# A two-dimensional spectral convolution on one core: weight preparation in parts, tail sums moved to TensorE, constants and zeros moved in time

## The diff under test

It does five things. (1) The preparation of a group's first-layer weights, ten VectorE instructions in a row after one unit of the middle, becomes one instruction after each of ten units. (2) Constants that VectorE prepared before the head are prepared between the head's units; PREPARED, the count of such steps, becomes 19. (3) TensorE awaits only `fw` at its start and no longer `iw`; `iw` has a third part, the second one negated. (4) In the tail TensorE makes sums and differences over w itself, as two accumulating matmuls for each tile; ScalarE copies two tiles, VectorE combines the forms, and GpSimd does nothing. (5) The zeros of the edge tiles of `sin` are loaded ahead of the waits for the scratch data; those of unit 0 before the head.

```diff
-WEIGHTS_FROM, WEIGHTS_AT = 3, 55
+WEIGHTS_FROM, WEIGHTS_AT, WEIGHT_PARTS = 3, 53, 10
@@ SyncE
+            def load_blank(u):
+                for b in range(2):
+                    if special(2 * u.first + b):
+                        for e in range(2):
+                            tiles = sin[:, u.first % SIN_SLOTS, e, b]
+                            for t, rows in enumerate((slice(65 - e, HALF), slice(0, 65 - e))):
+                                sp.dma_start(tiles[rows, t], blank[rows]).then_inc(sin_edge[u.slot], DMA)
             def load_sin(u):
                 slot = u.first % SIN_SLOTS
                 if u.first >= SIN_SLOTS:
                     sp.wait_ge(ih_out, u.count(2, 2 - 2 * SIN_SLOTS))
+                if u.first and not paired(u.first):
+                    load_blank(u)
...
-                        sp.dma_start(tiles[0][sin_rows], blank[sin_rows]).then_inc(sin_edge[u.slot], DMA)
-                        sp.dma_start(tiles[1][cos_rows], blank[cos_rows]).then_inc(sin_edge[u.slot], DMA)
...
-            sp.dma_start(iw[:, :, :, :], inv_w).then_inc(wconst_in, DMA)
+            sp.dma_start(iw[:, :, :, :], inv_w).then_inc(hconst_in, DMA)
+            load_blank(Index(0))
@@ TensorE
             def inv_alone(j):
-                for tile in range(4):
-                    inv_tile(j, tile)
-
-            pe.wait_ge(wconst_in, 2 * DMA)
+                pe.wait_ge(v_in[j.slot], j.uses(1, 2))
+                if j.first >= ALONE + 2:
+                    pe.wait_ge(vp_done, j.count(1, -1))
+                for form in (1, 0):
+                    lone = form == 1 and j.first % GUNITS == 0
+                    for v in range(2):
+                        bank = inv_bank(j, 2 * form + v)
+                        for cols, rows in (((slice(0, GC), 0), (slice(GC, PAIR), 1)) if lone
+                                           else ((slice(0, PAIR), form),)):
+                            for o in range(2):
+                                mm = nc.tensor.matmul(bank[:, cols], iw[:, rows, o + o * v],
+                                                      vmov[:, j.slot, form, o, cols], start=o == 0, stop=o == 1)
+                        mm.then_inc(inv_mm, 1)
+            pe.wait_ge(wconst_in, DMA)
@@ ScalarE
             def inv_alone(j):
                 if j.first < WUNITS:
-                    for form in range(2):
-                        inv_even(j, form)
+                    if j.first >= ALONE + 2:
+                        act.wait_ge(vp_done, j.count(1, -1))
+                    for v in range(2):
+                        act.wait_ge(inv_mm, j.count(4, v + 1))
+                        nc.scalar.activation(vw_of(j)[1][:, v * PAIR:(v + 1) * PAIR], inv_bank(j, 2 + v)[:, 0:PAIR],
+                                             ACT.Copy).then_inc(vev_done, 1)
                 store_y(act, j - 2)
@@ VectorE
-            def prepare():
+            def prepare(unit):
+                if unit == 1:          # ih
+                elif 2 <= unit < 6:    # fw_parts, iw_parts: a quarter each, two instructions
+                elif 6 <= unit < 8:    # m2: two instructions each
+                elif unit == 8:        # m2, negated part
+                elif 9 <= unit < 9 + WEIGHT_PARTS // 2:
+                    for part in range(2 * (unit - 9), 2 * (unit - 8)):
+                        prepare_w1(0, part)
+            def prepare_w1(g, part):   # the instruction of this number alone
...
             def fwd_alone(k):
...
                 fold_p(dve, nc.vector, k + 2)
+                if k.reg is None:
+                    prepare(k.first)
+            def combine(j):
+                dve.wait_ge(yt_rows, j.count(2, 0 if j.first == ALONE else -2))
+                for v in range(2):
+                    dve.wait_ge(vev_done, j.count(2, v + 1))
+                    dve.wait_ge(inv_mm, j.count(4, v + 3))
+                    bank = inv_bank(j, v)[:, 0:PAIR]
+                    c = bank.rearrange("p (r e c) -> p r e c", r=ROWS, e=2)
+                    s = vw_of(j)[1][:, v * PAIR:(v + 1) * PAIR].rearrange("p (r e c) -> p r e c", r=ROWS, e=2)
+                    to = vp_of(j)[:, :, :, v]
...
+                        nc.vector.tensor_tensor(to[:, 0].rearrange("p r e c -> p r (e c)"),
+                                                c.rearrange("p r e c -> p r (e c)"),
+                                                s.rearrange("p r e c -> p r (e c)"), ALU.add)
+                        nc.vector.tensor_tensor(to[:, 1, ::-1, 0], c[:, :, 0], s[:, :, 0], ALU.subtract)
+                        last = nc.vector.tensor_tensor(to[:, 1, ::-1, 1], s[:, :, 1], c[:, :, 1], ALU.subtract)
+                last.then_inc(vp_done, 1)
             def inv_alone(j):
-                for tile in range(4):
-                    inv_step(j, tile)
+                if j.first == ALONE:
+                    unfold_h(j - 1)
+                if j.first < WUNITS:
+                    combine(j)
+                if j.first > ALONE:
+                    unfold_h(j - 1)
...
-            prepare()
-            walk_w(dve, fwd_alone, 0, 2, GUNITS - 2, BESIDE)
+            walk_w(dve, fwd_alone, 0, 14, GUNITS - 2, BESIDE)
@@ GpSimd
-            walk_w(pool, unfold_p, ALONE, ALONE + 2, WUNITS, WUNITS)
-PREPARED = 17
+PREPARED = 19
@@ constants
+    inv_w = np.concatenate([inv_w, -inv_w[:, :, 1:2]], axis=2)
```

More of the change, by code:

```diff
@@ L176, in weights_due @@
     g = place(2 * at.first)[0]
-    return g + 1 if g < GROUPS - 1 and at.reg is None and at.first == first_unit(g) + WEIGHTS_AT else 0
+    part = at.first - first_unit(g) - WEIGHTS_AT
+    return (g + 1, part) if g < GROUPS - 1 and at.reg is None and 0 <= part < WEIGHT_PARTS else None
 def walk_w(engine, unit, first, start, end, last):
@@ L232, in spectral_conv @@
         fw = sb("fw", [128, 2, 3, 128])
-        iw = sb("iw", [128, 2, 2, 128])
+        iw = sb("iw", [128, 2, 3, 128])
         fw_parts = sb("fw_parts", [128, 2, 2, 2, 128], F32R)
@@ L613, in inv_tile @@
                 bank = inv_bank(j, tile)
-                alone = j.first >= ALONE
                 split = inv_split(j)
@@ L617, in inv_tile @@
                     pe.wait_ge(v_in[j.slot], j.uses(1, 2))
[L618 to L627, removed]
+                if split:
+                    pe.wait_ge(inv_lo_done, j.count(4, tile + 1 - 4 * INV_SPLIT))
+                if o:
+                    pe.wait_ge(vev_done, j.count(2, form + 1))
+                elif 2 * j.first + form >= 1:
+                    pe.wait_ge(vw_done, j.count(2, form))
                 lone = form == 1 and j.first % GUNITS == 0
@@ L778, in _ @@
             walk(act, unit)
+            act.wait_ge(vp_done, ALONE)
             walk_w(act, inv_alone, ALONE, ALONE + 4, WUNITS, WUNITS + 2)
@@ L836, in prepare_ones @@
                 steps[0] = 5
-            def prepare():
[L840 to L848, removed]
+            def prepare(unit):
+                top, bias = slice(0, BLOCK), slice(BLOCK, BLOCK + 1)
+                raw2 = raw_m[:, 0].rearrange("p (k o t) -> p k o t", k=NBLOCKS, t=2)
+                if unit == 1:
+                    dve.wait_ge(hconst_in, 4 * DMA)
+                    prep(nc.vector.tensor_copy(ih[:, :, :, :].rearrange("p a b d -> p (a b d)"), raw_i[:, 0:512]))
+                elif 2 <= unit < 6:
+                    whole, parts = ((fw, fw_parts), (iw, iw_parts))[unit // 2 - 1]
+                    whole = whole[:, unit % 2, 0:2].rearrange("p o s -> p (o s)")
+                    parts = parts[:, :, unit % 2].rearrange("p a o s -> p a (o s)")
+                    dve.wait_ge(wconst_in, DMA)
@@ L849, in prepare @@
                     prep(nc.vector.tensor_copy(parts[:, 0], whole))
                     prep(nc.vector.tensor_tensor(parts[:, 1], whole, parts[:, 0].bitcast(F32), ALU.subtract))
[L851 to L854, removed]
+                elif 6 <= unit < 8:
+                    dve.wait_ge(mlp_in, 3 * DMA)
+                    at, t = ((1, 0), (2, 1))[unit - 6]
@@ L855, in prepare @@
                     prep(nc.vector.tensor_copy(m2[top, :, at], raw2[top, :, :, t]))
                     prep(nc.vector.tensor_scalar(m2[bias, :, at], raw2[bias, :, :, t], LAMBDA, None, ALU.add))
[L858 to L879, removed]
@@ new lines, in prepare @@
+                elif unit == 8:
+                    prep(nc.vector.tensor_scalar(m2[top, :, 0], m2[top, :, 2], -1.0, None, ALU.mult))
+                    assert steps[0] == PREPARED
+                elif 9 <= unit < 9 + WEIGHT_PARTS // 2:
+                    for part in range(2 * (unit - 9), 2 * (unit - 8)):
+                        prepare_w1(0, part)
+            def prepare_w1(g, part):
+                raw, to = m1_raw[:, :, :, :], m1[:, g % 2]
+                b, kind = part % 5 // 2, part % 5 % 2
+                if part == 0:
+                    dve.wait_ge(w1_in, DMA * (g + 1))
+                    if g >= 2:
+                        dve.wait_ge(l1_mm, KX * (g - 1))
+                if part < 4:
```

(39 more changed lines are left out.)

## The computation

```python
def reference(x, w1, b1, w2, b2):          # x: (1, 256, 256, 768) f32, 8 blocks of 96 channels
    xf = rfft2(x, axes=(1, 2), norm='ortho')           # 256 rows (h) x 129 columns (w)
    xf = xf.reshape(B, H, W // 2 + 1, 8, 96)
    o1 = relu(complex_product(xf, w1) + b1)            # per block, 96 x 96, real and imaginary
    o2 = complex_product(o1, w2) + b2
    o2 = softshrink(o2, 0.01)                          # real and imaginary each
    return irfft2(o2, s=(256, 256), axes=(1, 2), norm='ortho') + x
```

## The kernel as it stood

| what | before |
|---|---|
| median of three runs | 5430.0 us (5429.68 to 5431.16) |
| the profiled execution: its time, its span | 5429.32 us, 5427.5 us |
| busy in the span: PE, DVE, ACT, POOL | 5273.1 (97%), 4612.7 (85%), 3253.4 (60%), 3162.9 (58%) us |
| HBM traffic over the span | 224 GB/s |
| the chain that ended last | PE 89%, DVE 4%, issue 3%, POOL 1% |
| PE idle before its instructions of line 561 | 22.6 us over 4128 instructions, 22.4 of it until DVE shrunk L931 |

### Its profile

How to read it: one execution, slowest core, us unless ns; L and a number is a source line. 1 busy time by engine, 2 the same in 40 slices (tenths; PEclk the granted TensorE clock), 3 DMA queues, 4 the chain that set the end, 5 groups by cost and what they waited for, 6 DMA issues and landing times.

```text
span 5427.5 us, 114248 instructions
## 1 busy us (share of the span) xinstructions
PE 5273.1 (97%) x32554; PEld 4708.3 (87%) x32554; DVE 4612.7 (85%) x7705; ACT 3253.4 (60%) x6945; POOL 3162.9 (58%) x2632
## 2 busy tenths in 40 slices
PE   8999999999999999999999999999999999999965
PEld 5799998888888888888888888888898889999942
DVE  8788888888888888888888889888888888899955
ACT  3577766665666666666566666666566666677721
POOL 4455446666666666666666666666666664222245
PEclk9999999999999999999999999999999999999977
DMA  9766667887888788877778878888787877666677
GB/s 284 233 183 185 178 190 225 241 242 217 240 235 235 235 234 247 236 235 236 227 229 243 240 233 236 238 244 236 219 240 234 235 234 210 188 186 186 180 217 210
DMA packets 2188771, 1218.01 MB, mean 224 GB/s; under 512 B 1661921, under 2 KB 2187089, under 8 KB 2188498
## 3 DMA queue, kind: packets, MB, share of 16 engines
q1 hardware_dynamic: 2116658, 1187.92, 75.3%
q10 hardware_dynamic: 71840, 26.75, 1.8%
HBM read 610.35 MB, written 603.98 MB: 224 GB/s over the span
## 4 chain that ended last, share of the span: by engine, by line
PE 89%; DVE 4%; issue 3%; POOL 1%; ACT 0%; SPq 0%; DMA 0%; DVEq 0%; POOLq 0%; ACTq 0%
PE h_chunks L527 12%; PE l_bank L561 12%; PE l_bank L562 12%; PE inv_bank L632 9%; PE fwd_bank L606 9%; PE ih_even L574 5%; PE ih_odd L574 5%; PE l_bank L544 4%; PE l_bank L545 4%; PE l_bank L547 4%; PE l_bank L546 4%; PE l_bank L548 4%; PE h_chunks L599 1%; PE inv_bank L636 1%; PE fwd_bank L599 1%
## 5 line engine op out<-in xcount | busy, mean ns | idle before, releaser
L815 POOL TENSOR_TENSOR pf<-hf 128x384 f32<-128x384 f32 x856 | 867.9, 1044 | 1041.7 <-DVE wmov L890 1041.7
L718 ACT ACTIVATE above<-l_bank,minus2l 128x384 f32<-128x384 f32 x1032 | 599.9, 581 | 847.6 <-PE l_bank L562 846.5
L561 PE MATMUL l_bank<-m,hid 97*128 97x192 f32 x4128 | 1014.5, 326 | 22.6 <-DVE shrunk L931 22.4
L562 PE MATMUL l_bank<-m,hid 96*128 96x192 f32 x4128 | 1010.2, 325 | 0.0
L1040 POOL TENSOR_TENSOR vp<-vw 128x768 f32<-128x768 f32 x232 | 437.4, 1885 | 962.9 <-DVE vw L960 962.9
L561 PEld LDWEIGHTS l_bank<-m,hid 97*128 97x128 f32 x4128 | 751.2, 190 | 241.2 <-issue 37.8
L931 DVE SCALAR_TENSOR_TENSOR shrunk<-l_bank,above 128x384 f32<-128x384 f32 x1032 | 569.0, 551 | 419.1 <-ACT above L718 418.6
L744 ACT ACTIVATE hid<-l_bank,bias 96x256 f32<-96x256 f32 x2064 | 845.1, 458 | 41.2 <-PE l_bank L548 36.1
L527 PE MATMUL h_chunks<-fh,sin 128*128 128x128 f32 x6192 | 860.7, 275 | 8.4 <-DMA sin<-in_blank 8.4
L735 ACT ACTIVATE shr_hi<-shrunk 128x384 fp32r<-128x384 f32 x1032 | 539.7, 523 | 526.8 <-DVE shrunk L931 496.7
L527 PEld LDWEIGHTS h_chunks<-fh,sin 128*128 128x128 f32 x6192 | 827.7, 191 | 9.0 <-issue 9.0
(11 more groups left out here) (106 smaller groups left out, 10240.9 us busy)
## 6 DMA issues: line engine op xcount, KB each, us to landing
s_scratch<-wout SPq DMA_DIRECT2D x512, 384.0 KB, 3.9
vmov<-s_scratch SPq DMA_DIRECT2D x512, 384.0 KB, 4.0
s_scratch<-sout SPq DMA_DIRECT2D x1016, 192.0 KB, 3.0
xt<-in_x SPq DMA_DIRECT2D x1008, 192.0 KB, 3.3
sin<-s_scratch SPq DMA_DIRECT2D x1008, 192.0 KB, 3.7
out_dram<-yt SPq DMA_DIRECT2D x874, 192.0 KB, 4.3
out_dram<-yt ACTq DMA_DIRECT2D x134, 192.0 KB, 2.3
xt<-in_x SPq DMA_DIRECT2D x32, 96.0 KB, 3.0
```

The source lines that it names most:

```text
L561: nc.tensor.matmul(bank, hid[:, s, 0, ky], m2[:, blk, 1:3], start=True, stop=False)
L562: mm = nc.tensor.matmul(bank, hid[0:BLOCK, s, 1, ky], m2[0:BLOCK, blk, 0:2], start=False, stop=True)
L815: last = vec.tensor_tensor(to[:, form, :, :, e].rearrange("p v r c -> p r v c"), hf[:, 0, e], hf[:, 1, e, ::-1], alu)
```

## A guess before measuring

TensorE was taken to bound the middle, a VectorE-GpSimd ring the old tail, TensorE or its input the new one. Savings of 38 (tail) + 4.5 + 4.5 (head, zeros) + 2 (middle) = 49 us gave 5381 us, range 5364 to 5402.

## Timing with the edit

The edit saved 1.3% of the run time.

The changed kernel takes 5357.2 us (median of four runs, 5356.4 to 5357.9) beside 5429.8 us for the kernel before: a ratio of 0.9867 with a 95% interval of 0.9855 to 0.9878, 72.6 us faster. The profiled execution took 5356.4 us, its span is 5354.6 us. The forecast was 5381 us with a range of 5364 to 5402, so the kernel came out faster than the range allowed.

The account below looks back on a forecast made before the run.

Parts of the forecast that it names:

- The step that failed: the middle: Middle: the weight burst is moved, not made smaller; splitting it returns 2 us of TensorE's 22.6 us idle at line 561.
- a ring of VectorE, GpSimd, VectorE: Tail: this mutual waiting sets the 6.76 us period; the change removes GpSimd's 3.8 us from it.
- TensorE's doubled matmuls: Tail: priced from the head, where two of four tiles take 2.58 us, so a unit takes 5.16 us.
- VectorE's share: Tail: VectorE's new work per unit, estimated at 4.2 us, below TensorE's 5.16 us.
- the wait for the loads: Tail: TensorE or its input ends last; moving 1.57 MB at 297 GB/s makes 5.3 us; period taken as 5.6 us.
- an earlier first matmul: Head: TensorE no longer awaits iw and starts near 11.3 instead of 16.18; about 4.5 us come back.
- zeros sent early: Start of the middle: half of sixteen small loads issued over 9 us are zeros now sent earlier; 4.5 us saved.
- TensorE at half clock through the tail: Tail: TensorE, waiting for loads every unit, gets half clock: 10.3 us a unit, 5535 us in all; chance of slower 0.02.

## Review

### Why the prediction had the direction right and the size wrong

The kernel became 72.6 us faster (5429.8 to 5357.2), where 49 were forecast. The main cause is the tail, the last group's inverse units that run alone: with the tail alone put back the kernel took 5398.6 us, 41.3 more. Changing only the order of VectorE's work in that old tail, so that VectorE and GpSimd no longer wait for each other, brought back 38.4 of them (5360.2 us). Next is the middle: with the ten weight instructions of a group put back in one row the kernel took 21.1 us more. Last is the head, the work before the middle, 8.5 us. The forecast had 38, 2 and 9 us for the three, so 19.1 of the 23.6 us by which it fell short are the middle's.

**The step that failed: the middle.** The forecast took TensorE's idle time before layer 2, 22.6 us in the whole execution, as the most that late VectorE work could cost, and 2 us of it as what the split would return. It had reasoned that the instructions are only moved and not made fewer. With the ten instructions put back in a row, after the same unit of the middle as in the kernel before, and nothing else, the kernel took 5378.3 us: 21.1 us more. Two things were missed. First, the idle time was not spread: the trace of the kernel before has waits of 4.7 us, one in each of three of the seven groups that prepare weights, and those three make 14.1 of the 22.6 us. This is its timeline around one of them:

```profile
1316.31 3.90 POOL L815 TENSOR_TENSOR pf<-hf 128x384 f32<-128x384 f32 x4 [3.77 <-DVE wmov L890]
...
1317.15 3.12 DVE L870 TENSOR_SCALAR m<-m_raw,sign 128x96 fp32r<-128x96 f32 x4
...
1320.58 3.83 DVE L875 SCALAR_TENSOR_TENSOR m<-m_raw,sign,m 128x96 fp32r<-128x96 f32 x4
...
1324.33 0.54 DVE L878 TENSOR_TENSOR m<-m_raw,m 128x384 fp32r<-128x384 f32 x1
...
1326.01 0.98 PE L561 MATMUL l_bank<-m,hid 97*128 97x192 f32 x2 [4.70 <-DVE shrunk L931]
```

Second, idle time is not all that a stall costs. Around it the kernel before made 106 matmul instructions in 25 us at a mean clock of 0.86:

```profile
1320.00:1345.00 25.00, 20.30 (x106) 17.86 (x105) 20.36 (x36) 11.12 (x24) 9.37 (x11) 0.86 0.52 151
```

The changed kernel made 159 at a clock of 1.00 in 25 us of the same kind of work:

```profile
1300.00:1325.00 25.00, 25.00 (x159) 22.35 (x158) 21.93 (x38) 15.82 (x34) 17.50 (x14) 1.00 0.84 242
```

The 53 that are missing are 8.3 us at that rate: 4.7 us of idle time, and the rest is the lower clock behind it (0.50 from 1325.0 to 1331.8 us, 1.00 from 1320 to 1325 and from 1331.9 to 1345). Counted so, three such places make 25 us. Matched one by one in the two traces, the matmuls of layer 2 fall behind by 7.7 or 7.8 us at each of the three places, 23.3 in all, and by 1.0 in a fourth group. In the other three groups the changed kernel loses 2.3 us against the kernel before, so the split is not free. That leaves 22.0 us, and with 0.7 from the middle's first steps it is the 22.7 us by which the middle became shorter. The trace has the same 6.8 us at a clock of 0.50 at each of the three places (from 1325.0, 2615.2 and 3905.5 us), and 1.00 in all the rest of the middle from 212.3 to 5178.6 us.

The four other groups fared better with the same burst. In one the burst took 2.6 us (from 689.25) and TensorE waited once, by 1.6 us, with the clock staying at 1.00:

```profile
693.09 0.56 PE L561 MATMUL l_bank<-m,hid 97*128 97x192 f32 x2 [1.58 <-DVE shrunk L931]
```

The other three did not wait; in one of them the burst took 4.1 us (from 4540.30), against 7.7 in the stalled groups. The length of the burst alone is no rule: with the ten instructions in a row one unit earlier still, TensorE idled in all seven groups, by 3.1 to 4.7 us, and the kernel took 5393.8 us. One of those bursts took 4.1 us, but stood behind sums that had themselves taken 3.42 instead of 1.82 us. By the timelines, what counts is how much stands ahead of the instruction that TensorE awaits; no run varied that alone.

**The tail: right in kind, 3 us short, and for half a reason.** The forecast said that GpSimd's 3.8 us would leave a ring of VectorE, GpSimd, VectorE with a period of 6.76 us, that TensorE's doubled matmuls (5.16 us a unit) or its loads would then end last, at 5.6 us, and that 38 us would be saved. The ring was there, and undoing the tail cost 41.3 us; the period came out as 5.39 us, and VectorE's share, an estimate of 4.2 us a unit for which the forecast gives no rows, as 3.9 (72% of 5.39). The term that was mis-sized is the wait for the loads: TensorE waited for them by at most 0.3 us at a time, and the memory moved 292 GB/s. With half of the tail's matmuls left out the kernel took only 13.7 us less, 0.43 us a unit, at 314 GB/s, and TensorE waited for its loads there, so the loads stood close behind TensorE but not ahead.

The reason was incomplete. GpSimd's work did not have to go: what closed the ring was the place of VectorE's sums over h between the two sums over w of the next unit. VectorE then idled 3.1 us for GpSimd, and GpSimd 3.1 us for VectorE, in turns. With the old tail and only that order changed, GpSimd at work and TensorE at single matmuls, the kernel took 5360.2 us instead of 5398.6. That is 38.4 of the 41.3 us. The changed kernel has the new order too: its VectorE combines a unit before it makes the sums over h of the unit before. Moving GpSimd's combining to VectorE, in the new order as well, gave 5360.7 us. Whether GpSimd's leaving would do as much in the old order was not run. Giving TensorE the sums as well, with GpSimd idle, is worth the other 3 us (5357.2 against 5360.2), at the edge of what these runs tell apart: the intervals of the two ratios, 0.9855 to 0.9878 and 0.9855 to 0.9888, overlap.

**The head: near.** Forecast were 4.5 us from an earlier first matmul and 4.5 from zeros sent early; undoing both cost 8.5 us. In the traces the first matmul came 5.4 us earlier, but the last matmul of the head only 2.8 us earlier (195.0 against 192.2): the head's matmuls idled 6.1 us for ScalarE's copies instead of 1.6, and those copies 82.7 us for their stores instead of 61.4. The gap before the middle fell from 8.4 to 4.4 us, which is the 4 us of the eight loads of zeros.

**The other side.** TensorE at half clock through the tail, 5535 us, did not come: in the changed tail TensorE's waits for loads were at most 0.3 us each, and the clock of 5200 to 5300 us was 1.00. The doubling behind the 10.3 us stands in the tail of the kernel before: at a clock of 0.50 (5240.1 to 5246.9 us) its pairs of matmuls started 1.28 us apart (at 5242.22, 5243.50 and 5244.78), where the forecast's 5.16 us for eight pairs are 0.645 each. Half clock did come at the tail's entry, where TensorE waited up to 1.9 us at a time for VectorE's `vmov_lo`: the 20 us from 5155 ran at a clock of 0.52, with TensorE busy 12.2 us. The kernel before had such a stretch at the same place (0.60 from 5173 to 5200).

```profile
5155.00:5175.00 20.00, 12.24 (x33) 8.33 (x32) 8.80 (x14) 3.19 (x7) 8.00 (x6) 0.52 0.47 139
5175.00:5200.00 25.00, 24.79 (x76) 13.82 (x75) 16.79 (x41) 3.99 (x9) 0.00 (x0) 1.00 1.02 285
```

**The forecast's own sums.** Counted as its 5381 us are, 32 units at 5.16 and at 6.2 us make 5367 and 5400 us, where the range has 5364 and 5402, and 10.3 us a unit makes 5531 us, where it has 5535. None of these slips decides anything: the measured 5357.2 lies outside either range.

### What to carry to other kernels

When two engines hand work back and forth and both idle, look at the order in one engine's program before moving work: here one swap in VectorE's order gave 38 us, and moving the work gave 3 more. Price a stall of TensorE by the instructions missing in the stretch around it, not by its idle time (here 7.7 us for 4.7 us of idle time), and look at the longest single wait of a group, not only at its sum. A burst of small instructions on an engine that is 85% busy belongs in pieces between the steps: left in a row, the same burst cost nothing in some groups and 7.7 us in others, and one unit earlier it cost 36.5 us in all instead of 21.1.

### What the runs showed of the hardware

- Some instructions of VectorE and GpSimd took longer while the other engine was at work. In the kernel before, the ten weight instructions of a group took 2.6 us from 689.25 us, with GpSimd idle, 4.1 us from 1960.03, with GpSimd busy for 1.9 of them, and 7.7 us from 1317.15, with GpSimd busy for 7.0. The four 128x96 TENSOR_SCALARs among them took 0.80, 2.32 and 3.12 us; one lasts 0.27 us at the median of that kernel and 1.05 us at most. Its sums over h (L972) took 0.95 to 0.96 us each where GpSimd was idle meanwhile (149 of them) and 1.74 to 1.77 us where it was busy throughout (350). VectorE's shrinkage (L931) took 0.54 to 0.56 us in either case. In the tail, the sums over h take 0.95 us each with GpSimd at rest, and 0.95 to 2.57 us in the kernel with the old tail reordered, where GpSimd works beside them (durations of the least, the median and the longest, in ns):

```profile
L989 DVE TENSOR_TENSOR yt<-vp x26: 945/1746/2567, 5204.1 to 5337.3; 128x768 f32<-128x768 f32 x26
L989 DVE TENSOR_TENSOR yt<-sout x25: 946/2283/2566, 5197.5 to 5331.8; 128x768 f32<-128x768 f32 x25
```

  A unit's two sums together take 3.44 us there instead of 1.83, and GpSimd's first instruction of a unit 2.55 instead of 1.80.
- Even so, overlap was the better choice: VectorE 94% and GpSimd 91% busy, at those 3.44 and 2.55 us, made a unit in 5.45 us; taking turns, at 1.83 and 1.80 us and 55% and 54% busy, they made one in 6.8.
- The memory moved 292 GB/s in the changed tail at a DMA share of 1.02, and 314 GB/s at 1.09 with half of the tail's matmuls left out, so a DMA share of 1.0 in the profile was not yet its limit.
